# Two split buffers at a feed-forward's front, and an expert stage whose first weights are split ahead of the barrier

### What is the reference?

```python
# expert feed-forward: the best of 8 experts per token
logits = xt @ Ws + bs
routes = jnp.argmax(probs, axis=-1)
h = jax.nn.gelu(jnp.einsum('td,edf->etf', xt, W1) + b1[:, None, :], approximate=False)
y = jnp.einsum('etf,efd->etd', h, W2) + b2[:, None, :]
out = jnp.take_along_axis(y, routes[None, :, None], axis=0)[0] * prob_max[:, None]
...
# last feed-forward
orig_out = jax.nn.gelu(x @ w1 + b1, approximate=False) @ w2 + b2
...
return orig_out + moe_out.reshape(orig_shape)
```

### What does the change do?

It has two parts. In the routing at the end of the linear attention ScalarE, and no longer SyncE, issues the weights of the first two expert tiles, as soon as the tiles are known; it then casts the first tile's weights, and VectorE subtracts them, still inside that block. SyncE loads the rows of tile 0 alone, and those of tile 1 are loaded in the experts' block. In the last feed-forward the split tokens get two buffers; both are filled at the front, and each group then fills the one for the group after next.

```diff
     def on_sync(sp):
         fill(sp, range(0, EXPERTS, 2))
+        sp.wait_ge(did, TILES_KNOWN)
+        row = sp.value_load(k.tile_row[0:1, 0:1], min_val=0, max_val=SLOTS - TT)
         sp.wait_ge(filled, 16 * EXPERTS)
-        sp.wait_ge(did, TILES_KNOWN)
-        e = [sp.value_load(k.tile_expert[0:1, t:t + 1], min_val=0, max_val=EXPERTS - 1) for t in range(2)]
-        load_weights(sp, e[0], 0)
         sp.wait_ge(k.scattered, 16 * SEQS)
-        for t in range(2):
-            row = sp.value_load(k.tile_row[0:1, t:t + 1], min_val=0, max_val=SLOTS - TT)
-            k.load_rows(sp, row, t)
-        load_weights(sp, e[1], 1)
+        k.load_rows(sp, row, 0)

     def on_scalar(act):
         fill(act, range(1, EXPERTS, 2))
+        act.wait_ge(did, TILES_KNOWN)
+        for t in range(2):
+            e = act.value_load(k.tile_expert[0:1, t:t + 1], min_val=0, max_val=EXPERTS - 1)
+            load_weights(act, e, t)
         act.wait_ge(did, SHIFTED)
         act.activation(ex, low, ACT.Exp).then_inc(exp_done, 1)
+        act.wait_ge(k.raw_dma[0], 48)
+        k.cast_weights(act, 0)
...
         then(dve.tensor_reduce(total, ex, X, ALU.add))
         then(dve.reciprocal(k.pmax, total))
+        dve.wait_ge(k.w_high, 3)
+        k.subtract_weights(dve, 0)
...
+    def cast_weights(act, r):
+
+        act.copy(k.we_split[:, r, 0, :], k.raw[:, r, 0, 0:F0]).then_inc(k.w_high, 1)
+        act.copy(k.we_split[:, r, 1, :], k.raw[:, r, 1, 0:F0]).then_inc(k.w_high, 1)
+        act.copy(k.b1_now[:, r, :], k.raw[:, r, 0, F0:F0 + FC]).then_inc(k.w_high, 1)
+
+    def subtract_weights(dve, r):
+
+        dve.tensor_tensor(k.we_split[:, r, 2, :], k.raw[:, r, 0, 0:F0], k.we_split[:, r, 0, :], ALU.subtract
+                          ).then_inc(k.w_low, 1)
+        dve.tensor_tensor(k.we_split[DB:P, r, 1, :], k.raw[DB:P, r, 1, 0:F0], k.we_split[DB:P, r, 1, :], ALU.subtract
+                          ).then_inc(k.w_low, 1)
...
                     k.load_weights(sp, e, j)
+                if live(t, 0, TILES, 1):
                     row = sp.value_load(k.tile_row[0:1, bass.ds(t, 1)], min_val=0, max_val=SLOTS - TT)
                     wait(sp, t_in, t - 1)
                     k.load_rows(sp, row, j)
...
     et = k.ctx.enter_context(nc.sbuf_tensor("e4_split", [P, 2, 3, GT], F32R))
...
-            low_parts(0)
+            low_parts(0, 0)
+            low_parts(1, 1)
             then(dve.memset(al[:, :, AR - 1:AR], 1.0), False)
...
-                if not (isinstance(g, int) and g == GROUPS - 1):
-                    low_parts(g + 1)
+                if not (isinstance(g, int) and g >= GROUPS - 2):
+                    low_parts(g + 2, par)
...
-                wait(act, u_in, FC * g)
+                wait(act, u_in, FC * (g - 1))
...
-            high_parts(0)
+            high_parts(0, 0)
+            high_parts(1, 1)
             act.wait_ge(did, 2)
             act.activation(ex, low, ACT.Exp).then_inc(exped, 1)
...
-                if not (isinstance(g, int) and g == GROUPS - 1):
-                    high_parts(g + 1)
+                if not (isinstance(g, int) and g >= GROUPS - 2):
+                    high_parts(g + 2, par)
```

More of the change, by code:

```diff
@@ L127, in tower @@
         k.bank = [ctx.enter_context(nc.psum_tensor(f"bank{i}", [P, 512], F32)) for i in range(8)]
-        keep = region("keep", 10316 + TILES + EXPERTS - SEQS * RD + SEQS * EXPERTS)
+        keep = region("keep", 10332 + TILES + EXPERTS - SEQS * RD + SEQS * EXPERTS)
         k.HL = keep.take(SEQS, DL)
@@ L167, in tower @@
             k.wide = Region(left.enter_context(nc.sbuf_tensor("wide", [P, WIDE], F32)), WIDE)
+            k.we_split = left.enter_context(nc.sbuf_tensor("expert_w1_split", [P, 2, 3, F0], F32R))
+            k.x_split = left.enter_context(nc.sbuf_tensor("expert_rows_split", [P, 2, 4, TT], F32R))
             with ExitStack() as right:
@@ L180, in tower @@
             k.wz_low = both.enter_context(nc.sbuf_tensor("wz_low", [P, WZ], F32R, side="right"))
-            k.we_split = left.enter_context(nc.sbuf_tensor("expert_w1_split", [P, 2, 3, F0], F32R))
-            k.x_split = left.enter_context(nc.sbuf_tensor("expert_rows_split", [P, 2, 4, TT], F32R))
             experts(nc, k, A)
@@ L623, in load_weights @@
             eng.dma_start(k.raw[DB * half:DB * (half + 1), r, 1, 0:F0], A["w1b_e"][:, e, :]).then_inc(k.raw_dma[r], 16)
+    k.w_high, k.w_low = sem("c_w_high"), sem("c_w_low")
+    def cast_weights(act, r):
[7 more added lines that the diff above has]
+                          ).then_inc(k.w_low, 1)
     k.load_rows, k.load_weights = load_rows, load_weights
+    k.cast_weights, k.subtract_weights = cast_weights, subtract_weights
     route_sync, route_scalar, route_vector = routing(k, load_weights)
@@ L881, in experts @@
     t_in, x_high, x_low, u_in, gelued = (sem("c_" + n) for n in ("t_in", "x_high", "x_low", "u_in", "gelued"))
-    w_high, w_low, o_in, y_ready = (sem("c_" + n) for n in ("w_high", "w_low", "o_in", "y_ready"))
+    o_in, y_ready = sem("c_o_in"), sem("c_y_ready")
+    w_high, w_low = k.w_high, k.w_low
     AH, BH, AL, BL = range(4)
@@ L953, in _ @@
             for t, j, b in steps(act, TILES, 2, 2, HEAD):
-                if live(t, 0, TILES):
+                if live(t, 0, TILES, 1):
                     act.wait_ge(raw_dma[j], 48 * (b + 1))
                     wait(act, u_in, BANKS * (t - 1))
-                    act.copy(ws[:, j, 0, :], raw[:, j, 0, 0:F0]).then_inc(w_high, 1)
-                    act.copy(ws[:, j, 1, :], raw[:, j, 1, 0:F0]).then_inc(w_high, 1)
                     wait(act, gelued, BANKS * (t - 1))
-                    act.copy(b1[:, j, :], raw[:, j, 0, F0:F0 + FC]).then_inc(w_high, 1)
+                    k.cast_weights(act, j)
                 if live(t, 1, TILES):
@@ L990, in _ @@
             for t, j, b in steps(dve, TILES, 2, 2, HEAD):
+                if live(t, 0, TILES, 1):
+                    dve.wait_ge(w_high, 3 * t + 3)
+                    k.subtract_weights(dve, j)
                 if live(t, 0, TILES):
[L992 to L995, removed]
                     dve.wait_ge(x_high, t + 1)
@@ L1425, in feed_forward @@
     ws = k.ctx.enter_context(nc.sbuf_tensor("w1_split", [P, 4, F0], F32R))
-    et = k.ctx.enter_context(nc.sbuf_tensor("e4_split", [P, 3, GT], F32R))
+    et = k.ctx.enter_context(nc.sbuf_tensor("e4_split", [P, 2, 3, GT], F32R))
     w2s = k.ctx.enter_context(nc.sbuf_tensor("w2_split", [P, FC, 2, D], F32R))
@@ L1453, in _, with low_parts @@
         def _(dve):
-            def low_parts(g):
+            def low_parts(g, par):
                 e4 = k.e4_all[:, bass.ds(g * GS, GS), :, :]
@@ L1459, in low_parts @@
                     v = lambda a: a.rearrange("p (a b) -> p a b", a=GS)
-                    dve.tensor_tensor(v(et[to, at, :]), e4[0:rows, :, i, :], v(et[0:rows, 2 * i, :]), ALU.subtract
+                    dve.tensor_tensor(v(et[to, par, at, :]), e4[0:rows, :, i, :], v(et[0:rows, par, 2 * i, :]), ALU.subtract
                                       ).then_inc(et_out, 1)
@@ L1553, in _, with high_parts @@
         def _(act):
-            def high_parts(g):
-                wait(act, u_in, FC * g)
+            def high_parts(g, par):
+                wait(act, u_in, FC * (g - 1))
                 e4 = k.e4_all[:, bass.ds(g * GS, GS), :, :]
-                act.copy(et[:, 0, :].rearrange("p (a b) -> p a b", a=GS), e4[:, :, 0, :]).then_inc(et_high, 1)
-                act.copy(et[0:DB, 2, :].rearrange("p (a b) -> p a b", a=GS), e4[0:DB, :, 1, :]
+                act.copy(et[:, par, 0, :].rearrange("p (a b) -> p a b", a=GS), e4[:, :, 0, :]).then_inc(et_high, 1)
+                act.copy(et[0:DB, par, 2, :].rearrange("p (a b) -> p a b", a=GS), e4[0:DB, :, 1, :]
                          ).then_inc(et_high, 1)
             act.copy(ws[:, 0, :], k.w1[:, 0, :]).then_inc(ws_high, 1)
-            high_parts(0)
+            high_parts(0, 0)
+            high_parts(1, 1)
             act.wait_ge(did, 2)
@@ L1609, in _ @@
                     o, c = bank[f % 3][:, :], slice(P * f, P * (f + 1))
[L1610 to L1614, removed]
+                    pe.matmul(o, ws[:, 0, c], et[:, par, 0, :], start=True, stop=False)
+                    pe.matmul(o, ws[:, 0, c], et[:, par, 1, :], start=False, stop=False)
+                    pe.matmul(o, ws[:, 1, c], et[:, par, 0, :], start=False, stop=False)
+                    pe.matmul(o, ws[:, 2, c], et[:, par, 2, :], start=False, stop=False)
+                    pe.matmul(o, ws[:, 3, c], et[:, par, 2, :], start=False, stop=True).then_inc(u_in, 1)
                     if f == 4:
```

### What does the profiler show before the change?

One profiled execution on the slowest core, in us unless ns is written; L12 is line 12 of the kernel. 1 busy time (PEld: TensorE's weight loads), 2 busy tenths in 40 slices (PEclk: granted clock), 3 DMA queues, 4 the chain that ended last, 5 costly groups with the idle time before them and its releaser, 6 DMA issues. The chain is left out here.

```text
span 1058.9 us, 23577 instructions
## 1 busy us (share of the span) xinstructions
PE 975.1 (92%) x7262; PEld 886.7 (84%) x7263; DVE 680.1 (64%) x1753; ACT 628.0 (59%) x2139; POOL 202.7 (19%) x403
## 2 busy tenths in 40 slices
PE   7989999259999995999999999999999999679998
PEld 6879988159999994888798989898989898559997
DVE  3825666523554432676887777878877777577765
ACT  2524444245665651676777777777777777575552
POOL 6512556600000002335111111111111110200000
PEclk9989999679999997999999999999999999889999
DMA  7642000376755531111000000000000000000001
GB/s 190 168 184 80 20 27 28 122 199 194 212 161 162 151 103 38 30 32 46 2 2 0 0 0 0 0 0 0 0 0 0 0 1 1 1 1 31 30 24 38
DMA packets 45469, 60.25 MB, mean 57 GB/s; under 512 B 12288, under 2 KB 36314, under 8 KB 44890
## 3 DMA queue, kind: packets, MB, share of 16 engines
q1 hardware_dynamic: 35754, 43.64, 14.0%
q0 software_dynamic: 4608, 9.44, 3.2%
q10 hardware_dynamic: 5040, 6.33, 1.7%
HBM read 43.71 MB, written 12.58 MB: 53 GB/s over the span
## 5 line engine op out<-in xcount | busy, mean ns | idle before, releaser
L1238 ACT ACTIVATE wz_a<-bank,attend_free 128x128 f32<-128x128 f32 x512 | 181.4, 367 | 115.9 <-DVE attend_free L1362 114.3
L1362 DVE TENSOR_REDUCE attend_free<-bank 128x4 f32<-128x512 f32 x128 | 88.0, 689 | 51.9 <-PE bank L1156 46.7
L1166 PE MATMUL bank<-tokens_turned,wz_high_and_b 128*128 128x256 f32 x384 | 109.2, 284 | 0.9 <-DVE tokens_turned L1401 0.9
L1169 PE MATMUL bank<-tokens_turned,wz_high_and_b 128*128 128x256 f32 x384 | 108.9, 284 | 0.0
L1167 PE MATMUL bank<-tokens_turned,wz_high_and_b 128*128 128x256 f32 x384 | 108.9, 284 | 0.0
L1168 PE MATMUL bank<-tokens_turned,wz_low 128*128 128x256 f32 x384 | 108.9, 284 | 0.0
L1170 PE MATMUL bank<-tokens_turned,wz_high_and_b 128*128 128x256 f32 x384 | 108.7, 283 | 0.0
L1238 ACT ACTIVATION_READ_ACCUMULATOR wz_a<-bank,attend_free 128x1 f32 x512 | 104.2, 204 | 0.0
L947 PE MATMUL bank<-wide,turned 128*128 x552 | 93.3, 326 | 0.0
L947 PEld LDWEIGHTS bank<-wide,turned 128*128 128x128 f32 x552 | 89.2, 190 | 0.0
L1122 POOL TENSOR_TENSOR attend_free<-attend_free,keep 128x1 f32<-128x1 f32 x64 | 12.6, 197 | 387.1 <-DVE attend_free L1295 387.1
(11 more groups left out here) (319 smaller groups left out, 2880.5 us busy)
## 6 DMA issues: line engine op xcount, KB each, us to landing
wide<-in_w1a_e SPq DMA_DIRECT2D x23, 387.0 KB, 3.5
wide<-in_w1b_e SPq DMA_DIRECT2D x46, 192.0 KB, 3.9
wide<-in_w_e SPq DMA_DIRECT2D x4, 1152.0 KB, 11.5
turned<-sorted_x SPq DMA_DIRECT2D x23, 192.0 KB, 3.2
sorted_y<-turned ACTq DMA_DIRECT2D x23, 192.0 KB, 3.2
out<-forward_free SPq DMA_DIRECT2D x32, 96.0 KB, 1.6
keep<-rows SPq DMA_DIRECT2D x16, 189.0 KB
wz_a<-in_wz SPq DMA_DIRECT2D x8, 204.0 KB, 3.5
```

Source lines behind the costliest of these rows:

```text
L1166: pe.matmul(o, wz[:, 0, m], src[:, AH, :], start=True, stop=False)
L1169: pe.matmul(o, wz[:, 1, m], src[:, BH, :], start=False, stop=False)
L1238: ins = act.activation(probs[:, par, a, :], bank[i][:, S * p:S * (p + 1)], ACT.Exp, bias=neg[:, par, a:a + 1], accum_out=sums[:, par, a:a ...
L1362: dve.tensor_reduce(neg[:, par, HP * odd:HP * (odd + 1)], bank[odd][:, :].rearrange("p (a b) -> p a b", a=HP), X, ALU.max, negate=True).th ...
```

### How long did it take before?

| | before |
|---|---|
| times of 3 runs, us | 1059.52, 1062.59, 1062.74 (median 1062.59) |
| profiled execution, us | 1060.69 |
| its span, us | 1058.9 |
| TensorE matmul busy, share of the span | 975.1 us, 92% |
| VectorE busy | 680.1 us, 64% |
| ScalarE busy | 628.0 us, 59% |
| expert weights, second part (`wide<-in_w1b_e`), median from issue to landing | 3.9 us |
| expert rows (`turned<-sorted_x`), median from issue to landing | 3.2 us |
| cast of 128x768 expert weights on ScalarE, mean of one | 835 ns |
| subtraction of 128x768 expert weights on VectorE, mean of one | 958 ns |

### What was expected?

The prediction took the kernel as bound by TensorE, 92% busy. Savings of 1.9 + 2 + 2.1 + about 1 = 7 us off 1062.59 gave 1055.5 us, range 1051.5 to 1059.5.

### Did it help?

The edit saved 1.1% of the run time.

The changed kernel took 1049.33 us (median of 4 runs, 1047.57 to 1050.31); the kernel before, on the same chip, 1062.21 us (4 runs, 1059.52 to 1062.74). The ratio is 0.989, with a 95% interval of 0.9862 to 0.9917. The forecast was 1055.5 us and its range ended at 1051.5: the direction was right, and the gain, 12.9 us between the medians (8.8 to 14.7 us by the interval), was nearly twice the 7.1 us that were expected.

The account below looks back on a forecast made before the run.

Parts of the forecast that it names:

- 1.9 + 2 + 2.1 + about 1 = 7 us: Whole kernel: gains from splitting ahead, the earlier barrier, the last feed-forward net, and clock loss not returning, off 1062.59 us.
- both parts act where it stands idle: Experts' barrier and last feed-forward: TensorE, 92% busy, is idle there, so what is saved reaches the end.
- experts' barrier: Before the first expert matmul: TensorE waits there for a chain on other engines; gains of 1.9 and 2 us claimed.
- weights split ahead: Behind the experts' barrier: only the rows' turning, casting and subtracting remain, about 2.6 us instead of 4.5, gaining 1.9.
- an earlier barrier: End of routing: weights' casts and subtractions done near 215 us, barrier at 215.7 instead of 217.86, gaining another 2 us.
- The rows of tile 1: Experts' block: they load behind the barrier, under the first hidden layer; no separate size given.
- 3.5 us of wait removed: Last feed-forward, before group 1's hidden layer: the second buffer removes TensorE's 3.47 us wait for split tokens.
- 1.4 us added to the scales' wait: Last feed-forward's front: more VectorE work delays the low-rank scales; the weight loads' wait grows from 0.54 to about 1.9 us.
- about 1 us of low clock that does not return: Last feed-forward, after the long wait: clock 0.59 for 3.8 us lost 1.5 us, which mostly should not recur.
- The rival: Experts' barrier: late weights hold it past 219 us while delayed scales eat the other gain; about 1066 us, slower chance 0.04.

### Why was the prediction too small?

**The measured gain has three sources, and the prediction priced two.** The third is the main reason for the miss: the change also adds 16 unused floats to the first on-chip region, which moves attention's tensors by 64 bytes a partition, and attention runs faster there. With these floats alone, and no instruction changed, the kernel took 1054.40 us against 1059.92 (ratio 0.9958, interval 0.9941 to 0.9976); the whole change without them took 1053.11 against 1059.92 (0.9947, 0.9931 to 0.9963). These are 4.5 and 5.6 us; the interval of the second, 3.9 to 7.3 us, holds the forecast gain of 7.1. In the traces attention gained 3.51 of the 11.2 us between the two profiled executions.

**The step that failed** is the sum, "1.9 + 2 + 2.1 + about 1 = 7 us": it counts only the places where TensorE stands idle, from the sentence "both parts act where it stands idle". Attention, 514 of the 1059 us, was taken as untouched because no line of its code changes. The line that enlarges the region, `keep = region("keep", 10316 + ...)` to `10332 + ...`, is in the full diff, but the list of the change's parts names two and not this one, and the prediction does not ask what it moves: this term stood at nothing without a reason. For 16 sequences of attention the runs show 242.1 us at the old place and 239.6 to 239.9 with tokens and products moved by 64 bytes, with TensorE busy throughout and its clock at 1.00 in both.

**The experts' barrier was sized right in the trace.** Forecast: 3.9 us, of which 1.9 from weights split ahead and 2 from an earlier barrier. Measured from the routing to the first expert matmul: 23.75 us before, 19.93 after, 3.82 us. The first expert matmul came 2.58 us behind TensorE's first matmul after the barrier (forecast about 2.6). The weights' cast and subtraction ended at 214.57 us (forecast near 215), in an execution whose routing began 1.01 us earlier. What released TensorE then was, by the profile, the landing of tile 0's rows 0.36 us later; the forecast named only casts and subtractions as what would come last. The rows of tile 1 cost nothing that shows: tile 1 kept 4.47 of tile 0's 4.83 us. The other 0.36 us went into tile 0, whose matmuls still start at the 0.50 clock level (1.2 GHz), after 19 us without a matmul, and stay at it for 5.5 us where it was 4.7.

**The last feed-forward was sized right for the reason given, and in part by luck.** Forecast: 3.5 us of wait removed, 1.4 us added to the scales' wait, and about 1 us of low clock that does not return, together 3.1. Measured: 128.47 to 125.21 us, 3.26, of which 2.18 up to the first matmul of group 1 (the second group of four sequences) and 1.08 behind it. The wait before group 1 fell from 3.47 to none, the weight loads' wait for the scales grew from 0.54 to 1.79 (forecast 1.9), and the clock behind it read 1.00, not 0.59. With the second buffer alone the stretch took 125.19 us and the kernel gained 0.41% (interval 0.19 to 0.64). The luck is in the term for the clock: in the eight traces of kernels with one buffer the same wait left the stretch at 127.28 to 130.48 us, so against another execution the same change would have shown 2.1 to 5.3 us.

**The rival did not come.** It had the weights land some 6 us later than estimated, so that the casts hold the barrier; ScalarE waited 0.17 us for them.

**What stays open.** Why the matmuls run at another pace there is open. In every placement that was tried attention was faster only where the tokens that TensorE streams had moved (moving only what lies behind them left 242.1 us). Their place is not the whole of it, since moving the tokens by 64 and the products by 128 bytes, or everything by 128, gave 240.9 and 240.8 us. The part at the barrier alone gained 0.17% in time (interval 0.01 to 0.33), 1.8 us of the 4.0 that its trace shows there; the forecast 3.9 us, 0.37%, lies outside that interval, so in time this part was forecast too large, and the reason is not shown.

### What carries over to other kernels?

Read every line of a diff for what it moves, allocations too: a size changed at the front of the memory moves all that lies behind it, and in a stretch that is bound by TensorE from end to end a pace that differs by 1% can cost as much as a wait of some microseconds (here 4.5 us beside 3.8 and 3.3). When the trace shows a gain in a stretch whose code is the same, split the change so that the allocation is a run of its own. Before crediting or tuning a TensorE-bound loop, try a few offsets of its operands, and measure each, since here neither "a multiple of 128 bytes" nor "any other place" predicted the result.

### What did the runs show of the hardware?

The pace of TensorE depended on where the loop's tensors lie. In one loop, with the same instructions and at the same clock, matmuls of 256 columns came on average 119.9 ns apart at one place of the streamed tokens and the tensors behind them, and 117.4 ns apart with all of these 64 bytes on. The gain is uneven over the five kinds of matmul (118.3, 116.7, 120.0, 116.7 and 115.6 ns to the next start), and three traces with this placement agree on each to 0.5 ns. The Trainium skill, "SBUF — State Buffer", section "Operand start alignment", lets an operand start at any multiple of its element size and adds that this is "about legality, not speed"; both offsets are legal by that, and the runs here show that they differ in speed, 242.1 against 239.6 to 239.9 us for 16 sequences.

The clock after a wait is not the same from run to run. Behind the same wait of 3.47 us in the last feed-forward TensorE's clock read 0.59 for 3.8 us in the kernel before, 0.50 and then 0.64 for 7.8 us with the part at the barrier alone, and 1.00 with the unused floats alone; the last feed-forward took 128.47, 130.46 and 127.28 us in them, and 128.50 to 130.48 in the five other kernels with that wait. In the three kernels that have the second buffer it took 125.14 to 125.21 us. So, in these traces, removing the wait also removed a spread of some 3 us.
